# A four-layer graph network on one core: layer norm one step sooner, score rows spread by DMA, positive attention sums added from PSUM

### What does this kernel compute?

```python
def block(x, layer):
    return x + layer(jnp.maximum(_layernorm(x), 0.0))

# L0, L3: attention over the neighbours (L3: relu, other weights)
h = jnp.matmul(input, W)
s1, s2 = h @ a1, h @ a2
e = s1[:, :, None] + s2[:, None, :]
e = jnp.where(e > 0, e, 0.2 * e)
masked = jnp.where(adj > 0, e, -9e15)
out = elu(jnp.matmul(softmax(masked), h))

# L1: mean of the neighbours, two projections, relu, layer norm with gamma and beta
agg = einsum('ij,bjf->bif', A, x) / maximum(deg, 1)
out = layernorm(relu(x @ W_self + b_self + where(deg > 0, agg @ W_neigh + b_neigh, 0))) * gamma + beta

# L2: softmax over the neighbours for each channel apart
feat = softplus(x * (w0 / sqrt(2)) + b0)
attn = softmax(where(adj > 0, feat * wa + ba, -1e9), axis=2)
out = einsum('bijd,bjd->bid', attn, feat)
```

### What was edited?

The layer norm of an item starts one step sooner, so a step now holds parts of five items (`z`, `a`, `b`, `m`, `f`): `sum_A`, `cent_A`, `var_A` and GpSimd's power belong to `z`, the product `h_A` to `a` in the step after. All engines have new sequences. The row `s1`, needed in all partitions, was made by four TensorE products and a 1024-wide copy by ScalarE; now TensorE transposes it, ScalarE copies 8 x 128 numbers, and two DMAs write it to DRAM and spread it to 128 partitions. The positive attention sums are no longer scaled and copied by ScalarE: VectorE adds them straight from PSUM to the scaled negative sums, in two halves, and TensorE's banks come free with these halves. L1 uses the projected values in place, without a copy.

```diff
+        def run(step):
+
+            items = [(l, b) for l in range(LAYERS) for b in range(B)] + [None] * 3
+            for k in range(LAYERS * B):
+                step(items[k + 3], items[k + 2], items[k + 1], items[k], items[k - 1] if k else None, k % 2)
+            step(None, None, None, None, items[LAYERS * B - 1], 0)
...
+            def spread_s1(a):
+                n, par = att_item(*a), a[1] % 2
+                sync.wait_ge(S["s1row_done"], n)
+                sync.dma_start(s1_rows[par], s1row[:, par]).then_inc(S["s1dram_done"], 16)
+                sync.wait_ge(S["s1dram_done"], 16 * n)
+                flat = s1_rows[par].rearrange("(o t) p -> o (t p)", o=1)
+                sync.dma_start(s1bc[:, par], flat.to_broadcast([P, N])).then_inc(S["s1bc_done"], 16)
+
...
+                    sync.dma_start(betas[:], w_in["L1_gnn_ln_beta"].rearrange("(o t d) -> o t d", o=1, t=1).to_broadcast([P, T, D]))\
+                        .then_inc(S["betas_in"], 16)
+            for b in range(B):
+                spread_s1((ATT3, b))
+                if b >= 4:
+                    store(b - 4)
+            for b in range(B - 4, B):
+                store(b)
...
-            def step(a, b, m, f, half):
-                rstd_A(a)
+            def step(z, a, b, m, f, half):
+                rstd_A(z)
                 rstd_F(f)
-                beta_A(a)
+                beta_A(z)
...
                     dve.wait_ge(S["top_done"], avg_item(*b))
-                v.tensor_tensor(rest[:, par, :, 0:w], top[:, par, :, 0:w], upper(top[:, par])[:, :, 0:w],
-                                ALU.subtract).then_inc(S["rest_done"], 1)
+                first = hc[:, b[1] % 3, :, D:2 * D] if b[0] == MEAN else top[:, par, :, 0:w]
...
+            def diff_half(m, par, k):
+
+                if not m or m[0] not in ATT:
+                    return
+                cs = CH // 2
+                ts = slice(2 * cs * k, 2 * cs * (k + 1))
+                dve.wait_ge(S["scaled_done"], CH * (att_item(*m) - 1) + cs * (k + 1))
+                plus = acc[:, cs * k:cs * (k + 1), 0:2 * VQ].rearrange("p c (t v) -> p c t v", v=VQ)[:, :, :, 0:V]
+                both = num[:, par, ts].rearrange("p (c t) v -> p c t v", c=cs)
+                v.tensor_tensor(both[:, :, :, 0:V], plus, both[:, :, :, V:VQ], ALU.add).then_inc(S["diff_done"], 1)
+
...
                 if not f:
                     return
-                dve.wait_ge(S["acc_free"], freed(*f, CH))
                 if f[0] in ATT:
-                    v.tensor_tensor(num[:, par, :, 0:V], num[:, par, :, 0:V], num[:, par, :, V:VQ], ALU.add)\
-                        .then_inc(S["diff_done"], 1)
+                    diff_half(f, par, 1)
+                else:
+                    dve.wait_ge(S["acc_free"], freed(*f, CH))
...
+            def step(z, a, b, m, f, half):
                 other = 1 - half
-
                 from_chan = f and f[0] == CHAN
-                if b and b[0] in ATT:
-                    sum_A(a)
+                if b and b[0] in ATT and not from_chan:
+                    h_A(a, half)
                     max_B(b, other)
-                    cent_A(a)
                     diff_F(f, other)
-                    if not from_chan:
-                        rden_F(f, other)
-                    else:
-                        fill(f, other)
-                    var_A(a)
+                    rden_F(f, other)
                     diag_B(b)
-                    if not from_chan:
-                        att_F(f, other)
-                    miss_B(b, other, 0)
-                    cmp_B(b, other, 0)
+                    att_F(f, other)
+                    masks(b, other, 0)
                     shift_B(b, other)
                     hm_B(b, f, other)
-                    h_A(a, half)
+                    sum_A(z)
                     top_B(b, other)
                     rest_B(b, other)
                     low_B(b, other)
-                    miss_B(b, other, 1)
-                    cmp_B(b, other, 1)
+                    cent_A(z)
+                    masks(b, other, 1)
                     elu_F(f, other)
-                    miss_B(b, other, 2)
-                    cmp_B(b, other, 2)
-                    if from_chan:
-                        rden_F(f, other)
-                        att_F(f, other)
-                    miss_B(b, other, 3)
-                    cmp_B(b, other, 3)
-                elif b and from_chan:
-                    sum_A(a)
-                    cent_A(a)
+                    diff_half(m, half, 0)
+                    masks(b, other, 2)
+                    var_A(z)
+                    masks(b, other, 3)
+                elif b and b[0] in ATT:
+                    h_A(a, half)
+                    max_B(b, other)
                     diff_F(f, other)
                     fill(f, other)
-                    var_A(a)
-                    rden_F(f, other)
+                    masks(b, other, 0)
                     diag_B(b)
+                    sum_A(z)
                     shift_B(b, other)
                     hm_B(b, f, other)
-                    att_F(f, other)
-                    h_A(a, half)
+                    cent_A(z)
                     top_B(b, other)
                     rest_B(b, other)
                     low_B(b, other)
-                    feat_A(a, half)
-                else:
-                    max_B(b, other)
-                    sum_A(a)
-                    cent_A(a)
+                    masks(b, other, 1)
+                    rden_F(f, other)
+                    att_F(f, other)
+                    diff_half(m, half, 0)
+                    masks(b, other, 2)
+                    var_A(z)
+                    masks(b, other, 3)
+                elif from_chan:
+                    h_A(a, half)
                     diff_F(f, other)
-                    var_A(a)
+                    fill(f, other)
                     rden_F(f, other)
-                    if f and f[0] == CHAN:
-                        fill(f, other)
                     diag_B(b)
                     att_F(f, other)
                     shift_B(b, other)
-                    ovar_F(f)
+                    sum_A(z)
+                    hm_B(b, f, other)
+                    cent_A(z)
+                    top_B(b, other)
+                    rest_B(b, other)
+                    low_B(b, other)
+                    var_A(z)
+                    feat_A(a, half)
+                else:
+                    h_A(a, half)
+                    diff_F(f, other)
+                    rden_F(f, other)
                     if b and b[0] == MEAN:
                         rest_B(b, other)
+                        low_B(b, other)
+                    diag_B(b)
+                    att_F(f, other)
+                    last_F(f, other)
+                    shift_B(b, other)
                     hm_B(b, f, other)
-                    h_A(a, half)
-                    if b and b[0] == MEAN:
-                        low_B(b, other)
-                    self_B(b, f, other)
-                    scale_F(f, other)
+                    sum_A(z)
+                    cent_A(z)
+                    ovar_F(f)
                     top_B(b, other)
                     if b and b[0] == CHAN:
                         rest_B(b, other)
+                        low_B(b, other)
+                    self_B(b, f, other)
+                    var_A(z)
                     elu_F(f, other)
-                    last_F(f, other)
-                    if b and b[0] == CHAN:
-                        low_B(b, other)
+                    diff_half(m, half, 0)
+                    scale_F(f, other)
                     feat_A(a, half)
 
...
-            def s1_A(a):
+            def s1_A(a, par):
                 if a and a[0] in ATT:
-                    if not very_first(a):
-                        act.wait_ge(S["below_done"], T * (att_item(*a) - 1))
-                    act.wait_ge(S["s1_done"], att_item(*a))
-                    s.activation(s1bc[:].rearrange("p (t k n) -> p k t n", k=2, n=P),
-                                 tp[:].rearrange("p k (t n) -> p k t n", n=P), ACT.Copy).then_inc(S["s1bc_done"], 1)
+                    act.wait_ge(S["s1t_done"], att_item(*a))
+                    s.activation(s1row[:, par], s1t, ACT.Copy).then_inc(S["s1row_done"], 1)
...
                     o = t % 2 * VQ
                     if l in ATT:
-                        s.activation(num[:, par, t, 0:V], acc[:, c, o:o + V], ACT.Copy, scale=ex[:, par, 2, t:t + 1])
                         last = s.activation(num[:, par, t, V:VQ], acc[:, c, o + V:o + VQ], ACT.Copy,
-                                            scale=ex[:, par, 3, t:t + 1])
+                                            scale=ex[:, par, 2, t:t + 1])
                     if l == MEAN:
                         last = s.activation(num[:, par, t, 0:D], acc[:, c, o:o + D], ACT.Copy, scale=rdeg[:, t:t + 1])
                     if l == CHAN:
```

(163 more changed lines are left out.)

98 lines of the change are left out of this document (44 added, 54 removed).

### Where does the old version spend its time?

How to read it: one execution, slowest core, us unless ns; L and a number is a source line. 1 busy time by engine, 2 the same in 40 slices (tenths; PEclk the granted TensorE clock), 3 DMA queues, 4 the chain that set the end, 5 groups by cost and what they waited for, 6 DMA issues and landing times.

```text
span 528.4 us, 21967 instructions
## 1 busy us (share of the span) xinstructions
PE 452.9 (86%) x9940; PEld 424.4 (80%) x9940; DVE 443.3 (84%) x837; ACT 366.3 (69%) x867; POOL 120.1 (23%) x95
## 2 busy tenths in 40 slices
PE   1669999999998988785797998989989899999995
PEld 0458889888898878674786998989979788988894
DVE  3698999999998578886779888889698999999882
ACT  1564999999995555546555666752777799888962
POOL 2201022221233245553321111111101202222000
PEclk9967999999998999998789898989998999999998
DMA  6600010111112232232001111101101111110121
GB/s 248 248 10 2 4 22 4 23 24 22 24 23 48 38 61 44 42 62 43 13 11 21 21 22 21 22 2 21 22 1 23 23 43 43 42 24 23 43 50 56
DMA packets 10365, 20.38 MB, mean 39 GB/s; under 512 B 2720, under 2 KB 2720, under 8 KB 9760
## 3 DMA queue, kind: packets, MB, share of 16 engines
q0 software_dynamic: 5616, 10.23, 10.8%
q1 hardware_dynamic: 3600, 4.52, 2.4%
q10 hardware_dynamic: 1056, 4.23, 2.1%
HBM read 6.65 MB, written 2.10 MB: 17 GB/s over the span
## 4 chain that ended last, share of the span: by engine, by line
DVE 31%; ACT 27%; PE 25%; issue 8%; POOL 2%; ACTq 0%; POOLq 0%; DVEq 0%
ACT below L811 12%; PE acc L1024 6%; PE acc L1027 6%; PE acc L1032 4%; PE pj L966 4%; DVE hits L435 3%; DVE rden L518 3%; DVE hits L443 3%; DVE cent L349 2%; DVE rest L480 2%; DVE lnsum L341 2%; DVE var L356 2%; ACT h L777 2%; DVE low L488 2%; ACT num L834 2%
## 5 line engine op out<-in xcount | busy, mean ns | idle before, releaser
L1024 PE MATMUL acc<-top,hits 128*128 128x65 bf16 x1024 | 193.2, 195 | 15.4 <-DVE hits L443 15.4
L1024 PE MATMUL acc<-rest,hits 128*128 128x65 bf16 x1024 | 193.1, 196 | 0.0
L1027 PE MATMUL acc<-rest,hits 128*128 128x65 bf16 x1024 | 193.0, 195 | 0.0
L1027 PE MATMUL acc<-low,hits 128*128 128x65 bf16 x1024 | 193.0, 194 | 0.0
L1027 PE MATMUL acc<-top,hits 128*128 128x65 bf16 x1024 | 192.9, 194 | 0.0
L1024 PE MATMUL acc<-low,hits 128*128 128x65 bf16 x1024 | 192.8, 194 | 0.0
L1032 PE MATMUL acc<-top,maskT 128*128 128x64 bf16 (+1 forms) x1024 | 144.0, 210 | 6.4 <-DVE low L488 6.4
L1032 PE MATMUL acc<-rest,maskT 128*128 128x64 bf16 (+1 forms) x1024 | 143.7, 210 | 0.0
L1032 PE MATMUL acc<-low,maskT 128*128 128x64 bf16 (+1 forms) x1024 | 143.7, 209 | 0.0
L811 ACT ACTIVATE below<-s1bc,hp 128x1024 int8<-128x1024 f32 x128 | 143.4, 1152 | 0.1
L282 POOL TENSOR_TENSOR rstd<-vare,mhalf 128x8 f32<-128x8 f32 x32 | 68.0, 2125 | 246.9 <-DVE vare L358 246.9
(11 more groups left out here) (144 smaller groups left out, 961.4 us busy)
## 6 DMA issues: line engine op xcount, KB each, us to landing
x<-dx POOLq DMA_DIRECT2D x31, 256.0 KB, 3.3
hits<-in_adj ACTq DMA_DIRECT2D x4, 1024.0 KB, 8.8
x<-betas POOLq DMA_DIRECT2D x8, 256.0 KB, 3.3
out_x<-x SPq DMA_DIRECT2D x8, 256.0 KB, 2.5
x<-in_x SPq DMA_DIRECT2D x1, 1536.0 KB, 14.7
x<-in_x SPq DMA_DIRECT2D x2, 256.0 KB, 2.7
betas<-in_L_gnn_ln_beta SPq DMA_DIRECT2D x1, 256.0 KB, 24.7
acol<-in_L_gnn_a ACTq DMA_DIRECT2D x4, 0.2 KB, 2.6
```

The costliest lines, as they stand in the source:

```text
L1024: mm(acc[:, c, o:o + V], C[:, par, j, rowt], cuts[s_][:, j, 0:V], start=(j == 0 and s_ == 0), stop=False)
L1027: last = mm(acc[:, c, o + V:o + VQ], miss[:, par, j, rowt], cuts[s_][:, j, V:VQ], start=False, stop=(j == T - 1 and s_ == 2))
```

### How fast was the old version?

| | before |
|---|---|
| median of three runs | 528.9 us (528.88 to 529.17) |
| profiled execution | 530.23 us, span 528.4 us |
| busy: TensorE, VectorE, ScalarE, GpSimd | 452.9, 443.3, 366.3, 120.1 us |
| mean granted clock of TensorE | 0.951 |
| one item in L0, in the chain of waits | 16.67 us |
| one item in L1 | 10.2 us |
| two items in L2 | 30.8 us |
| one item in L3 | 16.2 us |

### Faster or slower?

New time over old: 1.205, so slower.

The changed kernel takes 637.2 us (635.99 to 638.39) where the kernel before takes 528.9: 1.205 times as long (95% interval 1.203 to 1.207), 108 us slower. The profiled execution took 638.39 us, with a span of 636.6. The direction was as forecast; the size was not, and 637 lies above the range of 535 to 588.

What follows compares the result with a forecast made beforehand. No engine is full in a step; loops closed by the order of the lists set the pace. Attention +24, L1 +14, L2 +8, passages -10 sum to +36, so 565 us, range 535 to 588.

Steps and rivals of the forecast that it cites:

- The attention loop: L0 and L3: TensorE's 7.2 us to the spread maximum plus VectorE's 11.3 make 18.5 us an item, +24 us for 13.
- The score-row loop: Attention layers: score row after tile 5, ScalarE stopping for it, then four signs and the masks, about 18 us.
- The powers in L1: L1: VectorE's scaling waits for two GpSimd powers, 8.55 + 3.4 = 12.0 us an item, +14 us for 8 items.
- L2: Features' sum (3.31 us) two tiles ahead of the spread maximum: a loop of 16.8 against 15.4 us, +8 for six items.
- The passages: Between layers: the earlier layer norm gives back some 10 us.
- The other side: VectorE and ScalarE overlap more, loops don't close, removed work and earlier layer norm show: about 500 us; faster 0.17.
- the removed work: Attention items: about 3.3 us less ScalarE and 1 us less TensorE work each, alone allowing some 15.7 us an item.

### Why was the prediction right in its direction and wrong in its size?

**The main cause of the 108 us (637.2 instead of 528.9) is the new order of the engines' lists, not the new work.** With the order changed back or eased in five places, and the DMA of the score row, the add from PSUM and the earlier layer norm kept and the removed work left out as in the change, the kernel took 546.6 us: 91 of the 108 us were gone. The spread of the maximum put one tile sooner, ahead of the projection, was worth 41 us by itself, the two powers of GpSimd swapped 27 us, and the transpose of the normed item moved off the place right behind the last mask 22 us more. The other two places (VectorE's maximum ahead of the product of the layer norm, the score row one tile sooner) gave nothing on top of the first two. Two parts of the change were ruled out: with the positive sums copied by ScalarE again the time was 638.2 us, and with the score row's DMA taken off the path 636.1 us.

**The attention loop: right mechanism, undersized.** The prediction said that VectorE waits each step for TensorE to spread the maximum, that TensorE needs 7.2 us from the last mask to there, and that VectorE has 11.3 us left behind it: 18.5 us an item, or 24 us for 13 items. An item lost 5.7 us in L0 and 5.4 in L3, not 1.8 and 1.9, and the 16 attention items together 82 us. This is VectorE's timeline in one L0 step of the changed kernel, from the last mask of one item to the last mask of the next (start us, length us, engine, line, operation; in brackets the idle time before it and what ended it):

```profile
115.75 0.69 DVE L462 TENSOR_TENSOR hits<-hits,maskT 128x512 int32<-128x512 int32 x1
117.28 0.69 DVE L384 SCALAR_TENSOR_TENSOR h<-cent,rstd 128x512 f32<-128x512 f32 x1 [0.83 <-POOL rstd L301]
...
119.75 0.43 DVE L520 TENSOR_TENSOR num<-acc,num 128x260 f32<-128x260 f32 x1 [1.71 <-ACT num L866]
...
122.09 0.28 DVE L418 TENSOR_REDUCE mcol<-small 1x1 f32<-1x128 f32 x1 [0.96 <-PE small L1023]
...
127.58 0.24 DVE L431 TENSOR_SCALAR z<-hp,small 128x8 f32<-128x8 f32 x1 [3.29 <-PE small L1040]
...
138.57 0.69 DVE L462 TENSOR_TENSOR hits<-hits,maskT 128x512 int32<-128x512 int32 x1
```

The last mask ends at 116.44, the spread maximum is used at 127.58 and the next last mask ends at 139.26: 11.1 and 11.7 us. VectorE's part was right to 0.4 us. TensorE's part was mis-sized, 11.1 in place of 7.2, for two reasons that the rows show.

The first is the wait for the layer norm. `h_A` now opens VectorE's list in a step. At 117.28 it has waited 0.83 us for GpSimd's power, and TensorE's transpose, right behind tile 0, waits for it. The prediction counted the transpose, not the wait ahead of it. ScalarE's first sign and its copy of the last bank hang on the same place: the maximum stands behind `h_A`, and `num` at 119.75 waited 1.71 us.

The second is TensorE's clock. Windows of 2 us of the same step: length, then busy us of TensorE, its weight loads, VectorE, ScalarE and GpSimd with their counts, then TensorE's granted clock as a share of full speed, DMA share and GB/s:

```profile
110.00:112.00 2.00, 0.75 (x25) 0.62 (x21) 1.97 (x5) 2.00 (x6) 0.00 (x0) 1.00 0.38 133
112.00:114.00 2.00, 0.90 (x24) 0.93 (x24) 1.97 (x5) 2.00 (x2) 0.00 (x0) 0.91 0.45 137
114.00:116.00 2.00, 1.02 (x16) 0.70 (x13) 1.93 (x5) 0.05 (x1) 0.78 (x1) 0.50 0.00 0
116.00:118.00 2.00, 0.84 (x12) 0.68 (x12) 1.17 (x3) 0.00 (x0) 2.00 (x2) 0.50 0.00 0
118.00:120.00 2.00, 1.97 (x24) 1.91 (x25) 0.29 (x2) 1.84 (x4) 0.12 (x1) 0.50 0.74 129
120.00:122.00 2.00, 2.00 (x37) 1.94 (x35) 1.09 (x4) 1.51 (x4) 0.00 (x0) 0.50 0.02 2
122.00:124.00 2.00, 2.00 (x42) 2.00 (x40) 1.88 (x4) 1.38 (x3) 0.00 (x0) 0.53 0.06 12
124.00:126.00 2.00, 2.00 (x47) 1.99 (x44) 0.29 (x1) 0.00 (x0) 0.00 (x0) 1.00 0.00 0
```

And from TensorE's timeline there (columns as in VectorE's), the starts behind its waits, the first product of tile 1, and the transpose that follows tile 1:

```profile
113.10 0.19 PE L1071 MATMUL acc<-top,hits 128*128 128x65 bf16 x1 [2.35 <-issue]
...
116.50 0.23 PE L1071 MATMUL acc<-top,hits 128*128 128x65 bf16 x1 [1.28 <-DVE hits L462]
...
118.03 1.12 PE L986 MATMUL tp<-ident,h 128*128 128x128 f32 x4 [0.68 <-DVE h L384]
118.94 0.26 PE L1071 MATMUL acc<-top,hits 128*128 128x65 bf16 x1
...
121.59 0.46 PE L1023 MATMUL small<-ident,smx 128*128 128x128 f32 x1
```

TensorE is busy 0.75 and 0.90 us of the first two windows; it waits 2.35 us, for which the profile names no releaser (VectorE's add that frees the bank ends at 113.00, just before), then 1.28 us for the last masks and 0.68 us for the layer norm. From 114 on the granted clock is 0.50, the lower of its two levels (1.2 of 2.4 GHz), until about 124. It is 1.00 again after TensorE had been busy without a pause since 118. In between the products of a tile start 0.055 us apart instead of 0.031, so tile 1 takes 2.65 us (118.94 to 121.59) where the prediction had put 1.5. The loop makes waits, the waits lower the clock, and the lower clock lengthens the loop. With products that nobody reads put into those waits the clock stayed at 1.00, and the L0 item went from 22.4 us to 20.2 at best and 20.5 in the mean: about 2 us of the 5.7 lost are the clock, some 3.5 the order. VectorE's lines of that kernel, the end of the last mask and the use of the spread maximum:

```profile
139.57 0.69 DVE L462 TENSOR_TENSOR hits<-hits,maskT 128x512 int32<-128x512 int32 x1
...
148.78 0.24 DVE L431 TENSOR_SCALAR z<-hp,small 128x8 f32<-128x8 f32 x1 [1.77 <-PE small L1040]
```

TensorE's part is 8.5 us there, from 140.26 to 148.78. So of the 3.9 us by which 7.2 was too short, 2.6 go with the clock and 1.3 remain at the full clock. The Trainium skill (TensorE: Matmul & The Clock Gate, § What's actually happening) says that the gate knows two rates, half and full, and sets them by how busy the array has been lately; the trace agrees, by the windows at 0.50 and 1.00, the spacing of 0.055 and 0.031 us, and the clock that stayed at 1.00 once the waits were filled. The L0 window that the prediction rested on had a clock of 1.00, and its sum priced the new loop at that clock, though the loop itself makes TensorE wait.

**The score-row loop: near in time, not shown as the limit.** The prediction put a second loop, through the score row and the four signs behind it, at about 18 us. With the maximum spread one tile sooner, the item took 18.9 us in L0, and ScalarE's copy of the row then waited 1.20 us for TensorE, in a step like this one of that kernel:

```profile
141.50 0.27 ACT L803 ACTIVATE s1row<-small 8x128 f32<-8x128 f32 x1 [1.20 <-PE small L1012]
```

But moving the row one tile sooner, together with VectorE's maximum, gave nothing on top of that spread and the swapped powers (569.0 us where the two alone add to 568.8, the L0 item at 19.7). From there the L0 item fell to 17.8 us with TensorE's waits filled with products that nobody reads, and to 17.4 (the whole to 546.6) with the transpose moved off its place behind the last mask, where it waits for the layer norm. So that wait and the clock that falls with it held the step; that the row's loop ever did is not shown.

**The powers in L1: right mechanism, 12.0 predicted, 12.9 measured.** VectorE in the L1 step of the changed kernel:

```profile
252.65 0.17 DVE L378 TENSOR_SCALAR vare<-var 128x8 f32<-128x8 f32 x1
256.22 0.69 DVE L585 TENSOR_TENSOR em<-em,orstd 128x512 f32<-128x512 f32 x1 [3.40 <-POOL orstd L307]
...
259.54 0.69 DVE L551 TENSOR_REDUCE osum<-sr 128x8 f32<-128x512 f32 x1 [0.70 <-ACT sr L879]
```

It waits 3.40 us for the two powers, as forecast. The 0.70 us at 259.54, where the sum waits for ScalarE's relu with nothing in between, were left out of the sum; that is the 0.9 that was missing, within 0.2. With the two powers swapped the L1 item took 10.5 us and the whole got 27 us shorter. From GpSimd's add of the last L0 item to the residual to its add of the last L1 item, 29 us were lost where 14 were forecast: the first six distances grew by 16.3 us together, 2.65 each in the middle, and the last two, at the passage into L2, took 45.1 us where they had taken 32.4.

**L2: wrong.** The prediction said 16.8 us an item, +8 us over six. The item fell from 15.4 to 14.3 us, with TensorE busy 13.7 of 14.2, and over five items with the passage nothing changed. The step that failed is the length of the features' sum. It was taken as 3.31 us from the passage into L2, where the granted clock was 0.50; within L2, at a clock of 1.00, the 16 products took 1.90 us. The window of the first in the kernel before (columns as in the windows above), and the line of the second in the changed kernel:

```profile
251.46:254.77 3.31, 3.31 (x21) 3.31 (x20) 2.81 (x6) 1.64 (x4) 0.83 (x1) 0.50 0.00 0
...
404.97 1.90 PE L1026 MATMUL small<-feat,ones 128*128 128x64 f32 x16
```

That accounts for 1.4 of the 2.5 us by which 16.8 was too long; the rest was not taken apart. A duration of TensorE has to be read together with the clock of its stretch.

**The passages: wrong.** The earlier layer norm was to give back some 10 us at the passages between layers, a term that no row stood behind. By GpSimd's adds, the passage into L1 (the last two items of L0) gave back 1.4 us, the passage into L2 (the last two of L1) took 12.7 us longer, and the way from the fifth item of L2 to the first of L3 took 87.1 us where it had taken 67.2, 19.9 longer. That is some 31 us lost in place of 10 gained, more than half of the 72 us by which 565 was too low; the way into L3 holds that layer's first attention steps, so part of it is the attention loop again. The passage into L2 took 36.1 us with the powers swapped, so 9.0 of its 12.7 us are the two powers; the way into L3 took 75.9 with the five places moved, so 11.1 of its 19.9 are the order. The rest was not taken apart.

**The other side** (engines overlap more than counted, about 500 us) did not come: the removed work, about 2.3 us of ScalarE an item where 3.3 were forecast, went into idle time of ScalarE, which no longer set the step.

**What stays open.** Of the 18 us that are left at 546.6 us, GpSimd's adds put about 10 into L0 with the start and 7 into L1. In that kernel the second step of L0 alone took 25.4 us where it had taken 16.3, from one item's first product on TensorE to the next item's, and TensorE stood idle in it for 7.15 us without a wait that the profile names. This stop goes with a transfer that the change had moved, as the last section shows. The earlier layer norm by itself was not tested.

### What carries over to other kernels?

When engines run fixed lists, price a new order by its loops: start at one point of a step, follow every wait through all engines until the same point of the next step, and add the durations; the longest loop is the step, whatever the busy shares say. A result that another engine must transform and hand back (here the maximum, the power, the score row) belongs as early in its list as its inputs allow, with work that waits for nothing between the request and the use. When a loop leaves TensorE idle several times in a step, price its part at the halved clock as well and put both into the range. A gain that no row prices, as the one at the passages here, belongs into the range and not into the sum.

### What did the runs show of the hardware that was not expected?

Behind waits of no more than 2.35, 1.28 and 0.68 us TensorE's clock was halved for about 10 us, and the L0 steps had a mean granted clock of 0.80 to 0.81 (the one shown 0.80 over 22.81 us). Products of about 4 us an item in those waits kept it at 1.00.

In the second step of L0 TensorE stopped in the middle of a tile, with all its inputs there:

```profile
75.26 0.19 PE L1071 MATMUL acc<-top,hits 128*128 128x65 bf16 x1
79.30 0.20 PE L1071 MATMUL acc<-rest,hits 128*128 128x65 bf16 x1 [3.84 <-issue]
```

In the kernel before it was issued at 7.82, ahead of the first item's sum. In the kernel with 128 products that nobody reads in each attention step TensorE stood still for 11.02 us until 78.96, with the spread landed at about 77.0, and in the kernel with five places moved for 7.15 us until 74.07, with the spread landed at about 72.3.

One run moved the transfer without meaning to. With the DMA of the score row taken off the path, the queue reached the spread sooner: issued at 36.90, landed at about 52.5. There TensorE stopped in the first step, between two parts of a transpose whose input had long been ready:

```profile
47.32 0.90 PE L985 MATMUL tp<-ident,h 128*128 128x128 f32 x3 [2.91 <-DVE h L383]
54.06 0.47 PE L985 MATMUL tp<-ident,h 128*128 128x128 f32 x1 [5.84 <-issue]
```

The first step took 28.1 us there and the second 21.5, so the stop had moved with the transfer. In all nine kernels with the change, TensorE went on 1.3 to 2.0 us after the spread had landed. The traces also show what was missing meanwhile. In the changed kernel the DMA queue that the profile numbers q8 and calls "instruction" fetched three blocks of 16 KB from 44 to 60.7 us, none from 60.7 to 76.7, and the next from 77.00 to 78.06, 1.2 us before TensorE went on. That the transfer holds up TensorE's supply of instructions is therefore the likely reason; which engine that queue serves, the profile does not say, and no run moved the transfer alone.
